# Cross-attention with an FFN on one core: twelve of 32 weight pieces rounded during the projections, and the FFN's buffers shared with attention's

### Which function is being tuned?

```python
q = (layernorm(x) @ Wq + bq) * scale;  k, v = split(ctx @ Wkv + bkv)      # 2048 x 512, 16 heads of 32
q, k = fq_sym(q, axis=head_dim), fq_sym(k, axis=head_dim)                # int8 grid, max/127
v = fq_sym(v, axis=keys)
attn = fq_unsigned(softmax(einsum('bhqd,bhkd->bhqk', q, k)), axis=keys)  # 2048 x 2048 per head, max/255
x = x + einsum('bhqk,bhkd->bhqd', attn, v) @ Wp + bp
y = layernorm(x).astype(float8_e4m3fn)
hidden = gelu(y @ w_gating[0].astype(e4m3)) * (y @ w_gating[1].astype(e4m3))   # 512 -> 2048, bf16
x = x + hidden.astype(e4m3) @ w_linear.astype(e4m3)
```

### What was edited?

1. Twelve of the 32 weight pieces are rounded in the projections: nine in the key loop, in three of each four steps (ScalarE issues the loads and stores), three after GpSimd and ScalarE have finished the values. They use the projections' buffers. Attention rounds the other 20, one per token tile and two in four of them.
2. The key loop rounds by writing int8 and reading it back, in the place of an add and subtract of a constant, and forms the low part later in its step.
3. In attention the second product with v comes one head earlier, and the four parts of the output projection are spread as 1, 2, 1 over heads 13 to 15.
4. The FFN's x1 takes the place of attention's staged scores and Wp; its weights and yT take the place of the transposed keys. From the last scores on, rows and weights are loaded in attention's end, and the first four row tiles of y are made and transposed by DMA there. In the FFN the other 12 are made one a step in the first chunk, and transposed by DMA instead of on TensorE.

```diff
+W_PIECES = 2 * NT
+W_PARTS = 4
+FIRST_ROWS = BANK // P
+W_PIECES_FIRST = 12
+W_TWICE = (1, 5, 9, 13)
+WG_COLS = 2 * D * F // P // W_PIECES
+WL_COLS = F * D // P // W_PIECES
+W_COLS = WG_COLS + WL_COLS
...
+    W_EARLY = 9
+
+    def piece_at(n):
+
+        return n - n // QUAD if n % QUAD != QUAD - 1 and n - n // QUAD < W_EARLY else None
...
+        k8 = v8
+        w_sig = sb("w_sig_first", [P, W_COLS], FP32)
+        w_out = sb("w_out_first", [P, W_COLS], BF16)
+        w_lent = qint[:, 3:NT - 1, :].rearrange("p n d -> p (n d)").bitcast(FP32)
+        wg_from, wl_from, wg_to, wl_to = gating_pieces(A_wg), linear_pieces(A_wl), gating_pieces(wg_d), linear_pieces(wl_d)
+
+        def w_in(m):
+
+            if m < W_EARLY:
+                return w_lent[:, m % 2 * W_COLS:(m % 2 + 1) * W_COLS]
+            return Wkv[:, m % 2, 0:W_COLS]
...
+                def round_weights(m):
+
+                    pool.wait_ge(s_wabs, m + 1)
+                    nc.gpsimd.tensor_scalar(w_sig[:, :], w_sig[:, :], E4M3_LEAST, None, ALU.max).then_inc(s_wsig, 1)
+                    pool.wait_ge(s_wsig, m + 1)
+                    nc.gpsimd.tensor_tensor(w_in(m), w_in(m), w_sig[:, :], ALU.add).then_inc(s_wsum, 1)
+                    pool.wait_ge(s_wsum, m + 1)
+                    wait(pool, s_wout, m * 32)
+                    nc.gpsimd.tensor_tensor(w_out[:, :], w_in(m), w_sig[:, :], ALU.subtract).then_inc(s_wr, 1)
...
+                    if piece_at(n) is not None:
+                        round_weights(piece_at(n))
...
+                for m in range(W_EARLY, W_PIECES_FIRST):
+                    round_weights(m)
...
+                def load_piece(m):
+
+                    act.dma_start(w_in(m)[:, 0:WG_COLS], wg_from[m, :, :]).then_inc(s_win[m % 2], 16)
+                    act.dma_start(w_in(m)[:, WG_COLS:W_COLS], wl_from[m, :, :]).then_inc(s_win[m % 2], 16)
+
+                def store_piece(m):
+
+                    act.wait_ge(s_wr, m + 1)
+                    act.dma_start(wg_to[m, :, :], w_out[:, 0:WG_COLS]).then_inc(s_wout, 16)
+                    act.dma_start(wl_to[m, :, :], w_out[:, WG_COLS:W_COLS]).then_inc(s_wout, 16)
+
+                def magnitudes(m):
+
+                    if m > 0 and m != W_EARLY:
+                        store_piece(m - 1)
+                    if m + 1 < W_PIECES_FIRST and m + 1 != W_EARLY:
+                        load_piece(m + 1)
+                    act.wait_ge(s_win[m % 2], 32 * (m // 2 + 1))
+                    nc.scalar.activation(w_sig[:, :], w_in(m), ACT.Abs, scale=E4M3_SHIFT).then_inc(s_wabs, 1)
...
+                load_piece(0)
                 for n in range(NT):
                     p = n % 2
                     act.wait_ge(s_kval, n + 1)
                     wait(act, s_k3T[p], 16 * (n // 2))
                     nc.scalar.copy(krep[:, p, :, 0, :], kf[:, p, :, :]).then_inc(s_khi, 1)
+                    if piece_at(n) is not None and n > 0:
+                        magnitudes(piece_at(n))
                     act.wait_ge(s_krest, n + 1)
                     nc.scalar.copy(krep[:, p, :, 1, :], kf[:, p, :, :]).then_inc(s_kmid, 1)
+                    if n == 0:
+                        magnitudes(0)
                     if n == QUAD - 1:
...
+                store_piece(W_EARLY - 1)
...
+                act.wait_ge(s_v_ps, NT)
                 nc.scalar.copy(row[:, :], ps_r[:, :]).then_inc(s_row, 1)
+                load_piece(W_EARLY)
...
                     nc.scalar.copy(vint[:, n, :], v8[:, n % 2, :]).then_inc(s_vint, 1)
+                for m in range(W_EARLY, W_PIECES_FIRST):
+                    magnitudes(m)
+                store_piece(W_PIECES_FIRST - 1)
                 act.wait_ge(s_q03T, 2)
                 act.wait_ge(s_vint, NT)
+                act.wait_ge(s_wout, 32 * W_PIECES_FIRST)
...
-                    if n > 0:
-                        k_low(n - 1)
                     dve.wait_ge(s_krecip, n + 1)
-                    nc.vector.tensor_tensor(k, k, krecip[:, :].unsqueeze(2).broadcast_to([P, H, HD]), ALU.mult).then_inc(s_kdiv, 1)
+                    nc.vector.tensor_tensor(k8[:, p, :].rearrange("p (h d) -> p h d", h=H), k, krecip[:, :].unsqueeze(2).broadcast_to([P, H, HD]), ALU.mult).then_inc(s_kdiv, 1)
                     if n % QUAD == 0 and n > 0:
                         v_largest(n // QUAD - 1)
                     dve.wait_ge(s_kdiv, n + 1)
-                    nc.vector.tensor_scalar(flat(kf, p), flat(kf, p), ROUND, -ROUND, ALU.add, ALU.add).then_inc(s_kround, 1)
-                    dve.wait_ge(s_kround, n + 1)
-                    nc.vector.tensor_tensor(k, k, kscale[:, :].unsqueeze(2).broadcast_to([P, H, HD]), ALU.mult).then_inc(s_kval, 1)
+                    nc.vector.tensor_tensor(k, k8[:, p, :].rearrange("p (h d) -> p h d", h=H),
+                                            kscale[:, :].unsqueeze(2).broadcast_to([P, H, HD]), ALU.mult).then_inc(s_kval, 1)
+                    if n > 0:
+                        k_low(n - 1)
...
+                    if n == 3:
+                        dve.wait_ge(s_wr, W_EARLY)
...
+def ffn_layout(k3T):
+
+    wg = k3T[:, 0:2 * DC, :].rearrange("p (a c) f -> p a c f", a=2)
+    wl = k3T[:, 2 * DC:3 * DC, :].rearrange("p h (k d) -> p (h k) d", d=D)
+    return wg, wl, k3T[:, 3 * DC:4 * DC, :]
+
...
+    WN = W_PIECES - W_PIECES_FIRST
+    WG, WL, WC = WG_COLS, WL_COLS, W_COLS
...
-        Wp = sb("Wp", [P, DC, D], FP32)
+        Wp = x1c[:, LATE:NT, :]
...
-        staged = sb("staged_scores", [P, STAGES, KEYS], FP32)
+        staged = x1c[:, 0:LATE, :].rearrange("p (s a) d -> p s (a d)", s=STAGES)
...
+        y16 = [w_in[:, :].bitcast(BF16)[:, t * D:(t + 1) * D] for t in range(FIRST_ROWS - 1)] + [w_sig[:, :].bitcast(BF16)[:, 0:D]]
+        y8 = [w_sig[:, :].bitcast(FP8)[:, 2 * D + t * D:3 * D + t * D] for t in range(FIRST_ROWS)]
+        wg_s, wl_s, yT = ffn_layout(k3T)
...
+        def piece_at(t):
+
+            return t + sum(e < t for e in W_TWICE)
...
                 sp.wait_ge(s_x1out, 16 * LATE)
-                sp.dma_start(staged[:, :, :].rearrange("p s (a d) -> p (s a) d", d=D),
-                             x1_d[0:LATE * P, :].rearrange("(a p) d -> p a d", p=P)).then_inc(s_again, 16)
+                sp.wait_ge(s_scores, 4 * TILES)
+                sp.wait_ge(s_wout, 32 * WN)
+
+                def x1_rows_in(c):
+
+                    sp.dma_start(x1c[:, c * FIRST_ROWS:(c + 1) * FIRST_ROWS, :],
+                                 x1_d[c * BANK:(c + 1) * BANK, :].rearrange("(a p) d -> p a d", p=P)).then_inc(s_x1c[c], 16)
+
+                def ffn_weights_in(i):
+
+                    w, n = F // W_PARTS, F // P // W_PARTS
+                    for a in range(2):
+                        sp.dma_start(wg_s[:, a, :, i * w:(i + 1) * w],
+                                     wg_d[a, :, i * w:(i + 1) * w].rearrange("(c p) f -> p c f", p=P)).then_inc(s_w[i], 16)
+                    sp.dma_start(wl_s[:, n * i:n * (i + 1), :],
+                                 wl_d[n * i * P:n * (i + 1) * P, :].rearrange("(c p) f -> p c f", p=P)).then_inc(s_w[i], 16)
+
+                for c in range(LATE // FIRST_ROWS):
+                    x1_rows_in(c)
+                ffn_weights_in(0)
+                for t in range(FIRST_ROWS):
+                    sp.wait_ge(s_y16, t + 1)
+                    sp.dma_start_transpose(yT[:, :, t * P:(t + 1) * P], y16[t]).then_inc(s_y0, 16)
+                for i in range(1, W_PARTS):
+                    ffn_weights_in(i)
...
-                    round_weights(2 * t)
+                    round_weights(piece_at(t))
...
-                    round_weights(2 * t + 1)
+                    if t in W_TWICE:
+                        round_weights(piece_at(t) + 1)
...
-                    if t < NT and h in (12, 13):
-                        if h == 12 and t + 1 < NT:
+                    if t < NT and h in (11, 12):
+                        if h == 11 and t + 1 < NT:
                             pe.wait_ge(s_q3T, 2 * t + 3)
-                        if h == 12 and t + 1 == NT:
+                        if h == 11 and t + 1 == NT:
                             pe.wait_ge(s_attn, NG * t + 1)
-                        pv(NG * t + 1, h - 12)
-                    if t > 0 and h in (14, 15):
-                        if h == 14 and t < NT:
+                        pv(NG * t + 1, h - 11)
+                    if t > 0 and h == 13:
+                        if t < NT:
                             pe.wait_ge(s_attn, NG * t + 2)
-                        project(t - 1, 2 * h - 28)
-                        project(t - 1, 2 * h - 27)
+                        project(t - 1, 0)
+                    if t > 0 and h == 14:
+                        project(t - 1, 1)
+                        project(t - 1, 2)
+                    if t > 0 and h == 15:
+                        project(t - 1, 3)
...
+                def late_stats(c):
+
+                    for t in range(c * FIRST_ROWS, (c + 1) * FIRST_ROWS):
```

(140 more changed lines are left out.)

32 lines of the change are left out of this document (11 added, 21 removed).

### Where does the old version spend its time?

One profiled execution on the slowest core, in us unless ns is written; L12 is line 12 of the kernel. 1 busy time (PEld: TensorE's weight loads), 2 busy tenths in 40 slices (PEclk: granted clock), 3 DMA queues, 4 the chain that ended last, 5 costly groups with the idle time before them and its releaser, 6 DMA issues. The chain is left out here.

```text
span 1141.5 us, 20522 instructions
## 1 busy us (share of the span) xinstructions
PE 909.7 (80%) x7267; PEld 402.7 (35%) x7284; DVE 963.8 (84%) x1608; ACT 863.3 (76%) x1273; POOL 592.7 (52%) x447
## 2 busy tenths in 40 slices
PE   7999997778788777778786787786878634999996
PEld 3444342233333333333333333333333222444442
DVE  4798897999999999999999999998999746676775
ACT  1111154999999998998999998998999705888886
POOL 1121170667877877877678778677786630000000
PEclk9999997677777777886887977867767877999998
DMA  8566523899999989999999999999999959000101
GB/s 266 124 155 155 123 73 92 144 178 179 182 170 194 185 163 199 173 183 185 182 184 182 186 185 183 162 197 154 189 175 167 182 171 334 35 3 36 38 31 44
DMA packets 471013, 175.15 MB, mean 153 GB/s; under 512 B 438656, under 2 KB 449408, under 8 KB 470912
## 3 DMA queue, kind: packets, MB, share of 16 engines
q1 hardware_dynamic: 461968, 148.94, 68.2%
q0 software_dynamic: 7936, 23.08, 6.7%
q10 hardware_dynamic: 1008, 1.84, 0.5%
HBM read 49.15 MB, written 15.60 MB: 57 GB/s over the span
## 5 line engine op out<-in xcount | busy, mean ns | idle before, releaser
L912 ACT ACTIVATE prob<-staged_scores,bias 128x2048 uint8<-128x2048 f32 (+1 forms) x256 | 513.0, 2004 | 50.0 <-DMA wordsT<-prob 29.2
L815 DVE CUSTOM_DVE_ANT_0 staged_scores<-scores_most,zero,stats 128x1536 f32<-128x1536 f32 x256 | 462.6, 1807 | 8.6 <-PE scores_most L726 8.2
L726 PE MATMUL scores_most<-k3T,q3T 96*128 96x512 bf16 x768 | 280.0, 486 | 4.7 <-ACTq L937 4.7
L641 POOL CAST probT<-wordsT 128x2048 uint16<-128x2048 uint8 x128 | 240.5, 1896 | 72.2 <-DMA wordsT<-prob 70.9
L815 DVE CUSTOM_DVE_ANT_0 staged_scores<-scores_last,zero,least 128x512 f32<-128x512 f32 x256 | 207.2, 809 | 45.8 <-PE scores_last L726 14.4
L726 PE MATMUL scores_last<-k3T,q3T 96*128 96x512 bf16 x256 | 123.7, 483 | 111.4 <-DVE floor L815 110.7
L680 PE MATMUL misc<-probT,vint 128*32 128x128 f16 x4096 | 108.9, 269 | 66.6 <-POOL probT L641 41.0
L680 PEld LDWEIGHTS misc<-probT,vint 128*32 128x32 f16 x4096 | 82.1, 120 | 145.2 <-issue 126.8
L726 PEld LDWEIGHTS scores_most<-k3T,q3T 96*128 96x128 bf16 x768 | 88.9, 116 | 110.2 <-issue 69.8
L622 POOL TENSOR_SCALAR w_sig<-w_sig 128x768 f32<-128x768 f32 x32 | 67.9, 2123 | 95.6 <-ACT w_sig L875 95.6
L726 PEld LDWEIGHTS scores_last<-k3T,q3T 96*128 96x128 bf16 x256 | 25.6, 100 | 185.1 <-DVE floor L815 164.9
(11 more groups left out here) (115 smaller groups left out, 1246.8 us busy)
## 6 DMA issues: line engine op xcount, KB each, us to landing
w_in<-in_L_ffn_w_gating_dram POOLq DMA_DIRECT2D x32, 256.0 KB, 3.1
x_in<-in_x_dram SPq DMA_DIRECT2D x16, 256.0 KB, 2.8
cols<-in_x_columns_dram SPq DMA_DIRECT2D x4, 1024.0 KB, 5.8
xres<-in_x_dram SPq DMA_DIRECT2D x16, 256.0 KB, 3.4
w_in<-in_L_ffn_w_linear_dram POOLq DMA_DIRECT2D x32, 128.0 KB, 3.2
wg_scratch<-w_out POOLq DMA_DIRECT2D x32, 128.0 KB, 2.2
x_scratch<-x POOLq DMA_DIRECT2D x16, 256.0 KB, 3.2
x1c<-x_scratch SPq DMA_DIRECT2D x4, 1024.0 KB, 10.5
```

The source lines that it names most:

```text
L641: nc.gpsimd.tensor_copy(halves_out[:, G % GROUPS_KEPT, j, :, :, :], word_bytes[:, i % 2, :, :, :]).then_inc(s_split, 1)
L726: nc.tensor.matmul(out, q3T[0:PARTS * HD, h, :], k3T[0:PARTS * HD, h, u * BANK:(u + 1) * BANK], start=True, stop=True).then_inc(s_scores, 1)
L815: return nc.vector.tensor_tensor_reduce(staged[:, T % STAGES, u * BANK:(u + n) * BANK], scores, zero[:, :].broadcast_to([P, n * BANK]), st ...
L912: nc.scalar.activation(out, src, ACT.Exp, bias=bias[:, T % 2:T % 2 + 1], scale=-1.0, accum_out=sums[:, t % 2, h:h + 1]).then_inc(s_exp, 1)
```

### How long did it take before?

| what | value |
|---|---|
| time, median of 3 (lowest to highest) | 1141.48 us (1140.75 to 1145.92) |
| profiled execution: time, span | 1143.58 us, 1141.5 us |
| busy: PE, DVE, ACT, POOL | 909.7, 963.8, 863.3, 592.7 us |
| 27 to 57 us (key loop): PE, DVE, ACT, POOL busy in 30 us | 30.00, 22.97, 4.53, 4.70 us |
| 200 to 500 us (attention): PE, DVE, ACT, POOL busy in 300 us; DMA share | 231.62, 281.31, 277.96, 224.66 us; 0.97 |
| 500 to 800 us: the same | 226.03, 277.53, 274.20, 226.84 us; 0.98 |
| 200 to 900 us: tiles (VectorE's first of two operations), us a tile | 249, 2.81 |
| two successive tiles on VectorE start | 192.58 and 195.29 us |
| attention's last exponential ends; last statistics start | 913.34 us; 943.15 us |
| FFN: the fourth gate product starts; two later ones | 972.12 us; 980.05 and 982.64 us |

### What was predicted before the run?

It took ScalarE and VectorE as near 93% busy in attention and TensorE as bounding the key loop. Attention -8, projections +13 and handover -16 us sum to -11 us, so 1131 us; range 1118 to 1143 us, faster 0.67.

### Faster or slower?

Run time went up by 3.1%.

| | median us (lowest to highest) | profiled span | first scores | attention, first score to last exponential | last exponential to the FFN's first product | from there to the end |
|---|---|---|---|---|---|---|
| before | 1143.70 (1140.75 to 1146.32) | 1141.5 | 188.26 | 725.08 | 41.87 | 186.29 |
| changed | 1179.69 (1177.19 to 1180.52) | 1178.7 | 216.04 | 737.83 | 44.72 | 180.11 |
| difference | +36.0 | +37.2 | +27.8 | +12.8 | +2.9 | -6.2 |

The ratio is 1.0312, with a 95% interval of 1.0275 to 1.0348: the kernel became slower, where faster was forecast. The stage times are read from the timelines of the two profiled executions, and the last four differences sum, to rounding, to that of the spans.

The account below looks back on a forecast made before the run.

Parts of the forecast that it names:

- Attention was to gain 8 us from fewer pieces: Attention: twelve pieces fewer take 10 us from ScalarE; VectorE's need of about 2.70 us a tile limits the credit to 8 us.
- The key loop was to lose 0 to 3 us: Key loop, bound by TensorE: the added pieces just about fit, costing 0 to 3 us; removed VectorE rounding saves nothing.
- the queue of GpSimd and ScalarE: Key loop: a piece makes a loop of copy, GpSimd and ScalarE of some 8.6 us against a 6.9 us step.
- The three pieces behind the values were to cost 12 us: Projections' end: last three pieces run one after another once value casts end at 176.35 us, ending near 200 us; 12 us more.
- a piece was put at 7.6 us: Behind the values, each piece: 0.83 us on ScalarE, 5.8 us on GpSimd and about 1 us of issues, in sequence.
- The handover was to gain 16 us: Attention's end to FFN: with y and weights ready most of the startup delay goes, added VectorE rows give some back; net 16 us.
- the start of the fourth gate product: FFN's start: fourth product put at 972.12 us, where four steps of 2.59 us would need 8 us; interleaved transposes and copies blamed.
- VectorE's rows: Handover: four more rows in attention's VectorE tail, and 12 rows on VectorE in the first chunk, give some gain back.
- The strongest counter-case of the prediction: GpSimd's queue stalls the key loop by 10 us more, VectorE's bound keeps attention's 8 us, its tail eats 8 us of handover.

### Why was the prediction wrong?

The measured outcome is +36 us (1143.70 to 1179.69 us). The largest single cause is the second of the four products with v in each token tile, which the change moved one head earlier in attention: with it put back, together with the output projection behind it, the kernel took 1150.60 us instead of 1174.08 us, 23.5 us less. Both times are with plain copies in the place of the DMA transposes, as are all runs with something undone. With copies the change costs +36.3 us. Taken off in this order it splits into +23.5 us for that product, +21.2 us for the twelve weight pieces in the projections (by the profiled executions 28.8 us there and 1.5 us at the handover, less 9.6 us that attention gains) and -8.4 us for the rest. No run took the pieces away and left the product at its new place, so how far the two depend on each other is not shown.

1. **Attention was to gain 8 us from fewer pieces; it lost 12.8 us.** The step that failed is one that the prediction did not take: it put no price on the new places of the products, though the diff moves the second product with v and its copy from head 12 to 11. In the kernel before, that product already waited 0.90 us by the mean, most often for GpSimd's split, so the old place was just in time. A head is 2.69 us; asked for one head earlier, the product waits 3.20 us in TensorE's queue until the split is done, the scores queue behind it, and VectorE, whose steps set attention's pace, starves: head 12 takes 4.87 us instead of 2.70 us by the mean. With the old places put back head 12 took 2.69 us, and attention fell from 737.2 to 710.5 us.
2. **The gain itself was sized well.** 8 us were forecast for twelve pieces less in attention; all 32 pieces in attention against 20, the product at its old place, made 720.0 against 710.5 us: 9.6 us, with the copies.
3. **The key loop was to lose 0 to 3 us; it lost 12.5 us.** The prediction summed the queue of GpSimd and ScalarE (8.6 us in three steps of four, against 6.9 us) and found that it fits. It does: VectorE waited only 2.6 us for that chain. What it missed is that GpSimd's operations slow VectorE's own. An operation that reads two tensors from SBUF took 0.69 us alone; where it began beside an operation of GpSimd's with two inputs, it ended 0.55 us after that one and took 1.31 to 2.30 us. With GpSimd's rounding left out of the key loop, loads and stores kept, these operations returned to 0.69 us and the first scores came 10.7 us earlier. The Trainium skill says so in "GPSIMD Engine Reference", section "1. Specifications": GpSimd's SBUF interfaces are shared with VectorE, with contention for VectorE instructions in a 2-port performance mode or with two SBUF inputs. The trace agrees, down to the operation that reads PSUM and stayed at 0.692 us; the page gives no size, and here it is 0.24 to 0.70 us an operation by the mean over the loop. In the kernel before, from 44 to 131 us, none of these operations met one of GpSimd's. That attention bore the same pieces well fits, though no run tests it: VectorE's two large operations there read scores from PSUM, and stayed at 1.807 and 0.81 us.
4. **The three pieces behind the values were to cost 12 us; they cost 15.2 us.** The mechanism was right, one piece after another with TensorE idle. From the last value cast to the first scores it was 27.2 us instead of 11.9 us. The size was some 3 us short: a piece was put at 7.6 us, and the magnitudes of the three start 9.2 and 8.1 us apart. Between two pieces the four issues alone took 1.8 us (196.51 to 198.31 us), where about 1 us was assumed.
5. **The handover was to gain 16 us; it gained 3.3 us** (41.87 + 186.29 against 44.72 + 180.11 us; with copies it gained 5.9 us). What was taken out of the FFN's start came out: its first product comes 0.57 us after its block begins instead of 11.4 us, and from there the FFN is 6.2 us shorter. (The prediction took 972.12 us for the start of the fourth gate product. In the timeline before, gate products start at 955.21, 960.12, 965.06, 970.39 and 972.12 us, so it is the fifth; the two later ones that it used start at 979.89 and 982.48 us, 2.59 us apart all the same. Four steps of 2.59 us are 10.4 of these 16.9 us, and 6.5 us were there to be saved.) The failed step is that attention's end was taken as unchanged but for VectorE's rows: the block ended 44.1 us after the last exponential instead of 30.5 us. Three things in the trace make up the difference. First, statistics of eight rows stand in VectorE's queue ahead of the scaling of attention's last rows, and start only when those rows have come from HBM (965.40 us). The scaling starts 19.7 us after the last exponential instead of 13.5 us, and the last store is issued 28.7 us after it instead of 19.8 us. ScalarE is held by the same rows: its last copy of attention's output stands behind the root for them, and came 7.5 us after its product had ended (969.79 against 962.26 us). But VectorE was busy with the eight rows until 973.62 us, so an earlier copy alone would have gained little. Second, the last store landed 7.1 us after its issue instead of 2.3 us, with loads of the FFN's weights in flight; in the run that let it go before the last 4.7 MB of them it took 2.3 us again. Third, GpSimd's DRAIN at the end of the block began when the store had landed and took 7.9 us instead of 3.0 us, where it used to end before VectorE's statistics did. Letting the store go first lowered the whole by only 1.1 us, inside its spread: there SP's issues of the 4.7 MB closed the block, 1.5 us after the drain. What the order on VectorE costs by itself was not tried, and why the drain is longer stays open.

The range of 1118 to 1143 us left out both large terms, the moved product and GpSimd's hold on VectorE. The strongest counter-case of the prediction (GpSimd's queue stalls the key loop, about 1155 us; its terms add up to 1157 us) named the right loop for the wrong reason.

### What carries over to other kernels?

Before work is asked for earlier on an in-order engine, read how long it waited at its old place, over many tiles. If it already waits there, nearly the whole step to the earlier place is added to the wait (0.90 us became 3.20 us for a step of 2.69 us), and what the engine cannot hide stalls everything queued behind it. Before GpSimd gets work beside VectorE, ask which of VectorE's operations read two tensors from SBUF, and not only whether GpSimd's queue has room. And work put into the end of a block is free only if it stands behind the block's last results in every queue it uses, the DMA engines and the issuing engine among them.

### What did the runs show of the hardware?

A VectorE operation on 16 elements per partition lasted from 0.17 to 1.78 us: a tensor_scalar at 194.73 us began while GpSimd worked (194.20 to 196.48 us) and ended at 196.51 us. GpSimd is held in turn: of its 16 operations on the keys in the changed kernel, four began while a lengthened two-input operation of VectorE's ran and took 1.60 to 1.61 us; the others took 1.15 to 1.16 us.

GpSimd's DRAIN at the end of attention's block took 3.01 us in three kernels and 7.90 us in five, the same within 0.01 us each time. It is not counted as busy, and shows in the view of the block's own line.

Copies from SBUF to SBUF in runs of 256 bytes stood in for the DMA transposes to within 0.4% of the whole (1137.83 against 1142.01 us). In the changed kernel a DMA transpose of a 128x2048 tile of 16-bit values took 4.9 us from issue to landing, by the median; with copies, each of the two that together move the same tile took 4.1 us.
